# Gate projection of batch 0, one-hot ids and the order of decays and conv taps moved in a fused Mamba and mixture-of-experts kernel

### Which function is being tuned?

```python
def mamba(x):                                   # x: (8, 512, 256)
    x_ssm, x_gate = split(x @ in_proj_w.T + in_proj_b)
    x_conv = silu(depthwise_causal_conv4(x_ssm) + conv_b)
    Bm, Cm = split(x_conv @ bc_w.T + bc_b)      # 16 states each
    dt = softplus(x_conv @ dt_w.T + dt_b)
    A = -exp(A_log)                             # (256, 16)
    # for each t: h = h * exp(dt_t * A) + dt_t * B_t * x_t ; y_t = h . C_t + x_t * D
    y = scan(...) * silu(x_gate)
    return layernorm(y @ out_w.T + out_b + x) * ln_g + ln_b

def experts(x):                                 # x: (4096, 256)
    logits = silu(x @ rw1 + rb1) @ rw2 + rb2
    w = softmax over the two largest logits, 0 elsewhere
    h = silu(x @ we1[e] + be1[e])
    return x + sum over e of w[:, e] * (h @ we2[e] + be2[e])

xn = layernorm(x)
out = x + mamba(xn) + experts(xn)
```

### What does the change do?

In the placing stage, both pairs of one-hot buffers lie in `da`, and the product of one-hot and id is made by VectorE for 6 of 8 columns and by ScalarE for 2, instead of by GpSimd. The two gate projections of batch 0 and their activations move from step 0 ahead of the placing matmuls. The gather's index table is made ahead of the other two tables, and the gather waits for it alone; the loads of the second and third replicas of B and C, and of the tokens, wait for the first gather. At the start of the loop one state's decay is made ahead of the first hidden layer, and two more, with the start of the sum, behind it. In the loop each decay is one state further ahead; in step 8 three decays are made for the next batch instead of two. The conv taps of the next batch, three in step 2 and three in step 3, are all made in step 3. The step-size activations (`dt_in`) of steps 5 and 6 move behind the copy of x and the step's second decay.

```diff
...
         ob = [ring[:, q, :, :].rearrange("p k (a c) -> p (k a) c", c=P) for q in range(2)]
-        pair = [a.rearrange("p b k l -> p (b k l)") for a in (da[:, 0:2, :, :], gd[:, :, :, :])]
+        placed = da.rearrange("p b k l -> p (b k l)")
+        pair = [placed[:, q * 3 * CH * MC:(q + 1) * 3 * CH * MC] for q in range(2)]
         oa = [a[:, 2 * CH * MC:3 * CH * MC].rearrange("p (a c) -> p a c", c=MC) for a in pair]
+        IDS = 6
         ov = [a[:, 0:2 * CH * MC].rearrange("p (a v c) -> p a v c", v=2, c=MC) for a in pair]
...
 
-        uses = [("in", 0, 0), ("in", 0, 1)]
+        uses = [("in", 0, 0), ("in", 0, 1), ("gate", 0, 0), ("gate", 0, 1)]
         FIRST = ("up1", "yx", "tr0")
...
                 uses.append(("out", b - 1, 1))
-            uses += [("gate", b, 0), ("gate", b, 1)]
+                uses += [("gate", b, 0), ("gate", b, 1)]
             if b < B - 1:
...
                 sync.wait_ge(s_tables, 2)
-                for g in range(REPS):
+                load_rep(0)
+                sync.wait_ge(s_gathered[0], 16)
+                for g in range(1, REPS):
                     load_rep(g)
...
                 def gather(j):
-                    pool.wait_ge(s_tables, 2)
+                    pool.wait_ge(s_tables, 1)
                     if j > 1:
...
 
-                def ids_in(n):
-                    q = n % 2
-                    pool.wait_ge(s_values, 1)
-                    if n > 1:
-                        pool.wait_ge(s_placed, n - 1)
-                    pool.wait_ge(s_tile_onehot, n + 1)
-                    pool.tensor_tensor(ov[q][:, :, 0, :], oa[q],
-                                       idv[:, bass.ts(n, CH)].unsqueeze(2).to_broadcast([P, CH, MC]),
-                                       ALU.mult).then_inc(s_ids_in, 1)
-
-                for n in range(NCH):
-                    ids_in(n)
-
                 pool.wait_ge(s_out_rows, 16 * B)
-                pool.wait_ge(s_tables, 2)
                 for j in range(3):
...
                         at = n * CH + c
+                        if c >= IDS:
+                            act.activation(ov[q][:, c, 0, :], oa[q][:, c, :], ACT.Copy, scale=idv[:, at:at + 1])
                         act.activation(ov[q][:, c, 1, :], oa[q][:, c, :], ACT.Copy,
...
                     if i + 1 < IN:
-                        decay(b, i + 1, 0)
+                        decay(b, i + 1, 1)
                     if i == 7 and prepare:
...
                         hidden(s + 1, 0)
-                    if i == 1:
+                    if i == 1 and b > 0:
                         gate_in(b, 1, front["gate", b, 1])
...
                         hidden(s + 1, 1)
-                    if i == 0:
+                    if i == 0 and b > 0:
                         gate_in(b, 0, front["gate", b, 0])
...
                         conv_act(b + 1)
-                    if i == 5 and prepare:
-                        dt_in(b + 1, 0, front["dt", b + 1, 0])
-                    if i == 6 and prepare:
-                        dt_in(b + 1, 1, front["dt", b + 1, 1])
                     if i == 3 and b > 0:
...
                         copy_x(s + 2)
-                    if i + 1 < IN:
-                        decay(b, i + 1, 1)
+                    if i + 2 < IN:
+                        decay(b, i + 2, 0)
                     if i == 8 and prepare:
-                        for r in range(NU):
-                            decay(b + 1, 0, r)
+                        for r in range(NU + 1):
+                            decay(b + 1, r // NU, r % NU)
+                    if i in (5, 6) and prepare:
+                        dt_in(b + 1, i - 5, front["dt", b + 1, i - 5])
                     if s < MT:
...
                 act.activation(e2[:, 0:TT], l01[:, 0:TT], ACT.Exp).then_inc(s_exp2, 1)
+                for m in range(KD):
+                    gate_in(0, m, front["gate", 0, m])
                 for n in range(NCH):
...
                 act.wait_ge(s_a, 2)
-                for r in range(NU):
-                    decay(0, 0, r)
-
-                start_sum(0)
+                decay(0, 0, 0)
                 table_of(ACT.Silu)
...
                 table_of(ACT.Exp)
+                decay(0, 0, 1)
+                decay(0, 1, 0)
+                start_sum(0)
                 for b in range(B):
...
                         mean_var(last)
-                    if i in (2, 3) and k >= 5 and b < B - 1:
-                        tap(b + 1, i - 2, k - 4)
+                    if i == 3 and k % 4 > 0 and b < B - 1:
+                        tap(b + 1, k // 4, k % 4)
 
...
                     if n > 1:
-                        dve.wait_ge(s_ids_in, n - 1)
                         dve.wait_ge(s_weights_in, (n - 1) * CH)
...
                         dve.wait_ge(s_placed, n - 1)
+                    dve.wait_ge(s_tile_onehot, n + 1)
+                    dve.tensor_tensor(ov[q][:, 0:IDS, 0, :], oa[q][:, 0:IDS, :],
+                                      idv[:, n * CH:n * CH + IDS].unsqueeze(2).to_broadcast([P, IDS, MC]),
+                                      ALU.mult).then_inc(s_ids_in, 1)
                     dve.tensor_tensor(ob[q], k_iota.unsqueeze(1).to_broadcast([P, CH, P]),
...
                 dve.wait_ge(s_expert, 1)
+                dve.tensor_scalar(gid[:, :], ids, k_pad, float(TOK - 1), ALU.add, ALU.min).then_inc(s_tables, 1)
                 link(dve.tensor_scalar(sid[:, :], ids, k_pad, None, ALU.add))
                 dve.tensor_copy(wslot[:, :], psum["up0"][:, MC:2 * MC]).then_inc(s_tables, 1)
-                dve.tensor_scalar(gid[:, :], ids, k_pad, float(TOK - 1), ALU.add, ALU.min).then_inc(s_tables, 1)
 
...
                     e_after = expert(s + 2) if s + 2 < MT else None
-                    if i == 0:
+                    if i == 0 and b > 0:
                         proj_in(b, KD, front["gate", b, 0])
...
                         down(s, e, 1)
-                    if i == 0:
+                    if i == 0 and b > 0:
                         proj_in(b, KD + 1, front["gate", b, 1])
...
                 proj_in(0, 1, 1)
+                for m in range(KD):
+                    proj_in(0, KD + m, front["gate", 0, m])
 
...
                     chunk(n)
-                pe.wait_ge(s_first_read, 3)
-
-                turn_x(0)
                 pe.wait_ge(s_tables, 2)
+                turn_x(0)
+                pe.wait_ge(s_first_read, 3)
                 e = expert(0)
```

More of the change, by code:

```diff
@@ L1341, in _ @@
                     chunk(n)
+                pe.wait_ge(s_tables, 2)
+                turn_x(0)
                 pe.wait_ge(s_first_read, 3)
-                turn_x(0)
-                pe.wait_ge(s_tables, 2)
                 e = expert(0)
```

### What did one profiled run look like?

How to read it: one execution, slowest core, us unless ns; L and a number is a source line. 1 busy time by engine, 2 the same in 40 slices (tenths; PEclk the granted TensorE clock), 3 DMA queues, 4 the chain that set the end, 5 groups by cost and what they waited for, 6 DMA issues and landing times.

```text
span 900.9 us, 14388 instructions
## 1 busy us (share of the span) xinstructions
PE 776.0 (86%) x4533; PEld 627.6 (70%) x4533; DVE 785.1 (87%) x774; ACT 663.7 (74%) x1134; POOL 602.8 (67%) x391
## 2 busy tenths in 40 slices
PE   3993859998998999899998899989998999899932
PEld 2661648867786778777877787777777777679821
DVE  7817949799989988998899899989898989989993
ACT  1433678877689869986997779896888789769910
POOL 3580425767587767876777867885788588758851
PEclk9997979999999999999999999999999999999976
DMA  9949648567766886698678875787588766887531
GB/s 298 387 175 301 204 146 277 148 214 233 253 189 229 244 268 176 209 270 266 206 210 241 283 231 180 233 266 247 160 232 268 255 205 203 261 258 220 165 92 23
DMA packets 81927, 201.00 MB, mean 223 GB/s; under 512 B 7936, under 2 KB 41216, under 8 KB 81728
## 3 DMA queue, kind: packets, MB, share of 16 engines
q1 hardware_dynamic: 61424, 171.46, 56.4%
q0 software_dynamic: 19168, 26.59, 15.4%
q10 hardware_dynamic: 1264, 2.05, 0.7%
HBM read 174.38 MB, written 26.61 MB: 223 GB/s over the span
## 4 chain that ended last, share of the span: by engine, by line
PE 36%; DVE 17%; issue 11%; ACT 11%; DMA 10%; POOL 6%; POOLq 0%; DVEq 0%; ACTq 0%; SPq 0%
PE ps_up L1259 13%; PE ps_yx L1273 10%; PE ps_fr L1190 6%; DVE ps_drive L965 5%; DMA out<-yo,sid 5%; DVE ring L972 4%; DMA out<-xtok 3%; ACT da L782 3%; POOL y L598 3%; ACT L809 3%; DVE ps_drive L958 3%; PE ps_up L1253 2%; PE ps_fr L1215 2%; POOL out L587 2%; DMA xg<-xn_scratch,gid 1%
## 5 line engine op out<-in xcount | busy, mean ns | idle before, releaser
L598 POOL TENSOR_TENSOR y<-y,ring 128x1024 f32<-128x1024 f32 x126 | 322.9, 2563 | 58.6 <-ACT y L773 47.7
L965 DVE TENSOR_TENSOR_SCAN ps_drive<-da,ps_drive 128x1024 f32<-128x1024 f32 x128 | 293.7, 2295 | 26.4 <-ACT da L782 22.7
L1259 PEld LDWEIGHTS ps_up<-xgt,w1s 128*128 128x128 f32 x2272 | 281.1, 195 | 19.1 <-issue 9.6
L1259 PE MATMUL ps_up<-xgt,w1s 128*128 128x128 f32 x2272 | 280.9, 277 | 0.0
L1273 PE MATMUL ps_yx<-w,ht 128*128 x1136 | 268.3, 379 | 0.0
L1273 PEld LDWEIGHTS ps_yx<-w,ht 128*128 128x128 f32 x1136 | 204.7, 190 | 28.1 <-issue 5.0
L587 POOL DMA_INDIRECT out<-yo,sid x71 | 119.2, 1679 | 115.8 <-ACT yo L824 43.5
L809 ACT ACT_TABLE_LOAD x143 | 183.5, 1283 | 2.6
L782 ACT ACTIVATE da<-gd,col 128x511 f32<-128x511 f32 x256 | 168.7, 712 | 0.0
L958 DVE TENSOR_TENSOR ps_drive<-ps_u,rep 128x1024 f32<-128x1024 f32 x128 | 157.4, 1229 | 9.5 <-DVE ring L972 0.5
L972 DVE TENSOR_TENSOR ring<-ps_drive,rep 128x1024 f32<-128x1024 f32 x128 | 156.5, 1223 | 3.9
(11 more groups left out here) (172 smaller groups left out, 710.5 us busy)
## 6 DMA issues: line engine op xcount, KB each, us to landing
w1s<-in_we SPq DMA_DIRECT2D x71, 1024.0 KB
rep<-bc_scratch SPq DMA_DIRECT2D x128, 512.0 KB
w<-in_we SPq DMA_DIRECT2D x8, 1024.0 KB, 11.9
w<-in_x SPq DMA_DIRECT2D x8, 512.0 KB, 11.2
xn_scratch<-da SPq DMA_DIRECT2D x8, 512.0 KB, 7.0
out<-w POOLq DMA_DIRECT2D x8, 512.0 KB, 6.1
xnt_scratch<-xx SPq DMA_DIRECT2D x8, 512.0 KB, 5.6
xx<-xnt_scratch SPq DMA_DIRECT2D x8, 512.0 KB, 3.4
```

Of the source, the lines that this page charges most:

```text
L598: pool.tensor_tensor(y[:, :, :], y[:, :, :], ring[:, g % RING, :, :], ALU.add).then_inc(s_sum, 1)
L965: dve.tensor_tensor_scan(states, da[:, g % DECAYS, :, :].rearrange("p k l -> p (k l)"), states, 0.0, ALU.mult, ALU.add).then_inc(s_scanned, 1)
L1259: mm = pe.matmul(bank[:, c * P:(c + 1) * P], w1s[:, q, k, at:at + P], xgt[:, k, :], start=False, stop=(c == 3 and k == KD - 1))
```

### How long did it take before?

| | |
|---|---|
| median of 3 runs | 902.53 us (900.96 to 903.85) |
| profiled execution | 903.14 us |
| its span | 900.9 us |
| PE busy | 776.0 us (86%) |
| PEld busy | 627.6 us (70%) |
| DVE busy | 785.1 us (87%) |
| ACT busy | 663.7 us (74%) |
| POOL busy | 602.8 us (67%) |
| chain that ended last | PE 36%, DVE 17%, issue 11%, ACT 11%, DMA 10%, POOL 6% |

### Did it help?

The kernel now needs 1.7% less time.

The changed kernel takes 887.91 us as a median of 6 runs (883.35 to 893.69) against 902.91 us before (900.96 to 903.97): a ratio of 0.9834, 95% interval 0.9813 to 0.9854, or 15.0 us less. The profiled execution took 887.12 us with a span of 885.3 us, against a span of 900.9 us before. TensorE is as busy as before and VectorE 4 us busier; what went is waiting. Each trace is one execution, and what is read from a trace stands on that one.

The account below looks back on a forecast made before the run. No single engine was taken to set the main loop's end: interleaved engines wait for one another. About 6 us at the start plus 13 in the loop, 19 us off, gave 884 us, range 867 to 898.

Parts of the forecast that it names:

- The start gives about 6 us: Start of the loop: earlier gather and fewer activations give TensorE up to 9 us; VectorE keeps about 5 to 6.
- A quarter of 51.1 us of waits in the loop: Loop: VectorE's decay and first-tap waits and TensorE's copied-x waits overlap, so a quarter, 13 us, was counted as gain.
- Decays one state ahead end most of the decay waits: Loop: of VectorE's 18.3 us of decay waits, most should end, but not the one for a batch's first state.
- Taps in step 3 remove the waits of the first half: Loop: taps made in step 3 remove the first half's waits, within VectorE's 12.8 us for the first tap.
- Moving the id product off GpSimd is even: Before the loop: moving the id multiplication from GpSimd to VectorE and ScalarE neither gains nor loses.
- The strongest way to a slower end: Step 8: third decay and waiting decays hold ScalarE about 1 us each batch, delaying down projections; near 910 us, slower 0.10.

### Why was the prediction right, and where its steps were off?

The prediction was 884 us, with a range of 867 to 898 us, from two sources: about 6 us at the start and 13 us in the loop. The time was 887.91 us, 15.0 us less than before. The main cause has two parts. At the start, the first scan begins 4.9 us earlier, and the conv taps in step 3 keep this in batch 0. In the loop, ScalarE's new order shortens batches 1 to 6 by 8.0 us in all, from 94.3 to 92.6 us in the middle. Its largest piece is the step sizes behind the copy of x: put alone into the kernel before, they gave 896.41 us against 903.31. The waits that fell are TensorE's for the copied x (20.0 to 8.9 us), and VectorE's for a tap (12.8 to 4.1) and for decays (18.3 to 13.4).

1. *The start gives about 6 us: 3 us from the gather, 2.6 us from fewer activations ahead of the first hidden layer.* Right in mechanism, a little too large for VectorE. Ahead of the loop the gather was issued 1.8 us earlier, x was copied 4.9 us earlier and the first hidden layer started 7.4 us earlier; so the gather's part was nearer 5 us than 3, and the activations' part 2.5. VectorE's second scan, which waits for a decay made later, was 3.2 us ahead (135.84 to 132.63 us). With the start's parts alone in the old loop the kernel took 898.88 us, 4.4 us less by the medians and 3.4 us by the ratio of 0.9962. The step that was missed is what TensorE's lead meets: with the old taps, batch 0 became 1.4 us longer, since TensorE ran ahead until it waited 5.7 us for x, whose copy stood behind ScalarE's wait for the taps. The taps in step 3 are what makes the start's gain last: with the whole change but the taps, batch 0 took 98.5 us instead of 94.0, and the kernel 892.64 us instead of 887.91.

2. *A quarter of 51.1 us of waits in the loop, 13 us.* The term was too large. The waits fell by 24.7 us and the loop gained 10.3 us by the scans' starts, 1.7 of it in batch 0, 8.0 in batches 1 to 6 and 0.6 in the last. The quarter came from no row, so that it fell near is partly luck: half of the waits went, and under half of that became time. That they overlap was foreseen, but how was not: the two halves of the loop's change replace each other. In batches 1 to 6, the late step sizes alone brought a batch to 92.9 us; the decays and taps without the late step sizes (with the new start) brought it to 93.05; all together to 92.6; the new start alone left it at 94.3. Single batches of one trace differ by 1.6 to 5.5 us, so the step from 94.3 to about 93 is seen in each of these kernels, and the order of the last three figures is not shown. By the times, the decays one state ahead added nothing to the new start and the late step sizes (892.64 us without them and with them).

   A reading that fits these: chains of nearly equal length meet where one batch passes into the next. One runs through ScalarE's step size, table load and copy of x to TensorE; the other is VectorE's, and reaches TensorE through GpSimd's sum and the output projection. Shorten one, and the other takes over after about 1.3 us. With the late step sizes alone VectorE's wait at a batch's first scan fell to 0.7 to 1.4 us in batches 2 to 6, and TensorE's waits for GpSimd's sum grew from 3.2 to 10.9 us; with the step sizes put back TensorE's wait for x in step 7 stood at 0.7 to 1.5 us. That this is the whole coupling isn't shown. VectorE still waited at the first scan in most batches of every kernel, and the chain that ended last, followed back in six stretches of 94 to 95 us between 221 and 787 us, also runs through GpSimd's scatters and the adding store: 17 to 28 us in three of the six before, 5 to 16 us in all six of the changed kernel.

3. *Decays one state ahead end most of the decay waits except at a batch's first state.* Right on where they stay, wrong on "most": of the 18.3 us before, 13.6 stood at first scans already. VectorE's wait of 0.63 us at the fourth scan of most batches is gone; 13.4 us at the first scans remain. Not foreseen: the lead also leaves ScalarE less to do late in a batch. TensorE's waits of up to 0.9 us for a hidden layer's activation in step 8 (3.6 us in all before) are gone, even with the step sizes put back, and stand (5.3 us) where the new start alone was put in.

4. *Taps in step 3 remove the waits of the first half.* The wait fell from 12.8 to 4.1 us, but VectorE kept little of it. In batch 2 the first tap waited 2.17 us and then ran 2.37 us, 4.54 us in all; now the first does not wait, but the fourth waits 0.68 us and runs 3.30, 3.98 in all: a gain of 0.56 us. What was missed is that a tap's duration depends on GpSimd. It took 3.30 us when it met a 2.36 us sum on GpSimd, and 0.75 us when that sum was cut to 8 of 512 columns. The Trainium skill's page "SBUF — State Buffer", section "SBUF: two separate sides", says that VectorE and GpSimd share a pair of ports, and that of an operation of VectorE with two inputs from SBUF and one of GpSimd that reads SBUF, whichever starts first holds the pair for its whole length while the other is blocked. The trace agrees that the tap is blocked, as it ends about 0.6 us behind the sum. On the order it does not agree by the recorded starts, as the tap that was blocked began 0.38 us ahead of the sum.

5. *Moving the id product off GpSimd is even.* It was slightly better. VectorE's one-hot that met GpSimd's product took 1.75 us and takes 0.77 us now; the product costs VectorE 0.62 us. The gather's table was ready 1.8 us earlier (119.08 to 117.32 us by the starts), its place ahead of the other tables (0.5 us) included.

6. *The strongest way to a slower end, three decays ahead of the weighing in step 8.* It did not happen. The three decays take 3.77 us in a row there, but TensorE's waits for a weighing sum to 0.6 us.

### What carries over to other kernels?

When several engines in program order meet many times in a loop, add up no waits: put one part back or in alone, and read the period of the loop. Here two changes that each gave about 1.3 us a batch gave 1.7 together, and 24.7 us of waits that went were worth 10.3 us. An operation that can wait for something slow, here for a store to land, belongs behind whatever another engine is waiting for (6.9 us by the medians here); and an engine that gets ahead at the start keeps its lead only if the next thing that it needs is early too.

### What did the runs show of the hardware?

- A VectorE operation of 128x512 with both inputs in SBUF takes 0.73 us by itself and 2.4 to 3.3 us when it meets a GpSimd addition of 128x1024 (2.36 us). VectorE's times-B, scan and times-C, which have an operand in PSUM, keep 1.23, 2.30 and 1.22 us beside the same additions.
- Less work came with a slower loop. With one GpSimd sum in each batch cut to 8 of 512 columns, VectorE's tap beside it fell from 3.3 to 0.75 us, and the kernel rose from 887.91 us to 920.81 us. Whether VectorE's shorter work or GpSimd's did it isn't shown. The output's adding store took 10.7 us to land instead of 6.3, and TensorE waited 23.8 us for gathers, which GpSimd issues behind that store and behind scatters that wait for it. In the changed kernel itself the one batch of 96.9 us is the one whose store took 8.6 us (6.3 in the batch ahead of it); a tile of it was turned 2.70 us late for its gather:

```profile
479.53 1.62 POOL L591 DMA_INDIRECT out<-yo,sid  x1 [4.33 <-issue]
...
483.72 1.02 POOL L582 DMA_INDIRECT xg<-xn_scratch,gid  x1 [0.17 <-issue]
```

```profile
490.09 0.44 PE L1234 MATMUL ps_up<-ident,xg 128*128 128x128 f32 x2 [2.70 <-DMA xg<-xn_scratch,gid]
```

  The scatter stood 4.33 us, and the gather behind it reached TensorE late. A long store alone does not make a long batch: another of 8.1 us in the same trace stands in a batch of 93.4 us, and the kernel before had 7.5 to 9.9 us in every batch. Why the store lands later in some batches, and in nearly all with the short sum (9.4 to 11.8 us in six of seven), stays open; no run took it apart.
